# A graph network on one core: sort groups of 33 tiles in three bfloat16 parts in place of 16 tiles in float32, with the one-hots on VectorE

## The chip, the cores and the metric

One core of a Trainium2 chip runs the whole program. The metric is the device time of one execution in microseconds (us). Before the change it is 5637.0 us, the median of 3 runs (5636.84 to 5640.05).

## What is computed

6250 nodes of 256 numbers, and 206250 edges: 100000 random pairs, the same pairs reversed, and one self-loop for every node. The edges come sorted by `dst`.

```python
edge_index = stack([src, dst])
# layer 0: message passing, sums by dst
agg = segment_sum(concat([x[src], edge_attr_64]) @ W_message, dst)
h   = layer_norm(relu(agg) + x);  x1 = x + norm(x + mlp(h));  x1 = layernorm(x1)
# layer 1: attention, softmax and sums by src (tgt = src, nbr = dst)
h   = lrelu(x1 @ w_W + w_b);      edge_h = lrelu(edge_attr_128 @ ew_W + ew_b)
e   = concat([h[src], h[dst], edge_h]) @ a_W + a_b
alpha = softmax of e over the edges of one src
out = layernorm(x1 + lrelu(segment_sum(alpha * h[dst], src)))
```

Layer 0 needs the edges by `dst`, as they come. Layer 1 needs them by `src`, so the kernel sorts an edge's record (its key, which is neighbour and lane, and its logit r) into 49 buckets of 128 `src` nodes each.

## The kernel before

A tile is 128 edges, one in each partition; there are 1612 of them. A block is 128 nodes; there are `NB` = 49. `L` = 16 is the number of tiles in a sort group.

**Preparation.** VectorE (DVE) decodes the indices. Then it builds a one-hot of the buckets for each sort group (`here`, line 379) and TensorE (PE) counts with it how many edges each group sends to each bucket (`cnt_bc`). From the counts come the places of each group's records (`at_all`), and for each group the number of rounds of 128 records that its fullest bucket needs: `q_start` and `q_end` are the running sums of those rounds (lines 410 to 419). Line 420 compares the total with the number of groups `NS`, and line 422 makes `redo` out of it: 1 if the total is not above `NS`, and `NS` if it is.

**The pass loop** (lines 433 to 1105). The number of passes is the larger of `EP` = ceil(1612 / (2 * L)) = 51 and the sum over the blocks of the passes each needs at `SA` = 35 tiles. A pass does four things side by side, in an order written out by hand, at steps kk = 0 to 31:
- `edge`, 32 tiles: PE multiplies a 128-wide edge tile (`feats`) by `w_edge` (line 615, float32) and adds the bias (line 616, bfloat16); DVE reduces it to a logit in `r_cur` (line 926). Four PSUM banks are the ring between them.
- `add_rows`, 35 tiles: GpSimd (POOL) gathers rows of x by index (`rows`, line 584), and PE multiplies them by a one-hot of the local dst (`hot`, line 953), at line 630. POOL needs the indices in `picked`, which DVE copies at kk = 19 and kk = 31.
- the sort, two groups of 16 tiles. DVE finds the buckets (`find`, 880), counts them (`totals`, 889), scans (`scan`, 894), masks (`mask`, 899) and reduces to a rank within the bucket (`rank_of`, 904); it tags key and logit with the bucket one-hot (909, 915). ScalarE (ACT) turns the rank into a one-hot slot (`slots`, 749 and 753, two instructions for |rank - i| and relu(1 - that)). PE multiplies (`sort`, 649, float32): `tagged` is the stationary operand of 2 * 49 columns and `slot` the moving one of 128. The result holds 128 record places for each bucket, and POOL writes it to DRAM (line 576). A record whose rank is over 128 has no slot and is not in it.
- the node work of the block that the last pass finished.

**The redo stage** (lines 1109 to 1263) is for the records that have no slot. It runs over `redo` groups, and in each over the rounds `q_start` to `q_end`. For a group, DVE runs `find`, the cast `hb`, scan, mask, rank and both tags again in float32, each waiting for the one in front of it (1165 to 1177), with the triangle matmul on PE (1204) in between. For a round, DVE makes the slots (1187) and lowers the ranks by 128, PE sorts (1211), ACT copies and POOL writes 128 more places of each bucket (1251). The next round's slots wait for the sort in front of them. With `redo` = 1 it runs group 0 alone, which changes nothing in the result.

**The attention stage** (lines 1269 to 1536) reads the sorted records back and gathers the neighbours' rows, and a last stage normalizes and writes out.

Of the kernel before, what the change touches and what calls it, by code (L numbers as in the profile page):

```python
# [30 lines left out]
L = 16  # L31
EB = 4
SUMS = (5, 5, 5, 4, 4, 4, 4, 4)
# [10 lines left out]
def sizes(n_nodes, n_edges):  # L44
# [3 lines left out]
    passes = max(-(-used // (2 * L)), 2)  # L48
    tiles = (passes + 2) * 2 * L
# [6 lines left out]
def build(nc, a, n_nodes, n_edges):  # L56
# [16 lines left out]
    N2 = 2 * NB  # L73
# [6 lines left out]
    with ExitStack() as top:  # L80
# [30 lines left out]

        iota = sb("iota", [P, P])
# [14 lines left out]
        below_bf = sb("below_bf", [P, P], BF16)  # L127
        ones_bf = sb("ones_bf", [P, P], BF16)
        iota_one = sb("iota_one", [P, P])
        iota_b = sb("iota_b", [P, NB])  # L130
# [5 lines left out]
        key = sb("key", [P, NT], F32, mid)  # L136
# [4 lines left out]
        block_i = sb("block_i", [P, NPM + 1], I32, early)  # L141
        tile_i = sb("tile_i", [P, NPM], I32, early)
        edges_i = sb("edges_i", [P, NPM], I32, early)
        base_go = sb("base_go", [P, NPM, 2], BF16, early)

        with ExitStack() as ctx:
# [4 lines left out]
            here = [sb(f"here{b}", [P, L, NB], BF16, ctx) for b in range(2)]  # L151
# [89 lines left out]
            def _(pe):  # L241
# [7 lines left out]
                for g in range(NS):  # L249
# [4 lines left out]
                    for t in range(L):  # L254
                        ins = nc.tensor.matmul(bank[:, at:at + NB], ones_bf[:], here[g % 2][:, t, :], start=(t == 0), stop=(t == L - 1))
# [14 lines left out]
            def _(dve):  # L270
# [25 lines left out]
                link(v.tensor_copy(iota_b[:], iota_i[:, 0:NB]))  # L296
                link(v.tensor_scalar(iota_one[:], iota[:], 1.0, None, ALU.add))
                link(v.tensor_tensor(pick[:], ident[:, 0:NB], ident[:, NB:N2], ALU.add))
                link(v.tensor_scalar(upper_half[:], lane[:], float(NB), float(SPAN), ALU.is_ge, ALU.mult))
# [34 lines left out]
                link(v.tensor_copy(hi_f[:, 0:NT], hi_i[:]))  # L334
                link(v.tensor_scalar(dst_i[:], dst_i[:], NB * P - 1, None, ALU.min))
                link(v.tensor_tensor(key[:], dst_i[:], low_i[:], ALU.add))
# [26 lines left out]
                link(v.tensor_scalar(edges_i[:], gnum_c[:, 0:NPM], float(EP + 1), None, ALU.min))  # L363
# [5 lines left out]
                link(v.tensor_copy(block_i[:], block_f[:]))  # L369
                link(v.scalar_tensor_tensor(jumps_p, gnum_c[:, 0:NPM], float(SA), jumps_p, ALU.mult, ALU.add))  # L370
                link(v.tensor_scalar(jumps_p, jumps_p, begin[:, 0:1], float(USED), ALU.add, ALU.min))
                link(v.tensor_copy(tile_i[:], jumps_p))
# [60 lines left out]
        with ExitStack() as ctx:  # L433
# [19 lines left out]
            feats = sb("feats", [P, 2 * EB * P], F32, ctx)  # L453
            unused = sb("unused", [P, EB, D + 2], BF16, ctx)
            a_relu = sb("a_relu", [P, D + 2], F32, ctx)
            r_cur = [sb(f"r_cur{u}", [P, L], F32, ctx) for u in range(2)]
            hf = sb("hf", [P, NB, L + 1], F32, ctx)
            keep = sb("keep", [P, NB, L + 1], BF16, ctx)
            hb = [sb(f"hb{u}", [P, L, NB], BF16, ctx) for u in range(2)]
            tot = sb("tot", [P, NB], BF16, ctx)  # L460
            upto = sb("upto", [P, NB, L + 1], F32, ctx)
            mine = sb("mine", [P, L, NB], F32, ctx)
            rank = [sb(f"rank{u}", [P, L], F32, ctx) for u in range(2)]
            slot = [sb(f"slot{u}", [P, L, P], F32, ctx) for u in range(2)]
            tagged = [sb(f"tagged{u}", [P, L, 2, NB], F32, ctx) for u in range(2)]
# [15 lines left out]
            x1_cur = sb("x1_cur", [P, D], F32, ctx)  # L481
# [13 lines left out]
                "picked_ready", "tot_ready", "base_ready", "rel_ready", "go_ready", "keyed")}  # L495
# [7 lines left out]
            SORT, S_PS = banks[4][0:N2, 0:P], banks[5][:, 0:W0]  # L503
# [13 lines left out]
            def block_at(eng, p):  # L517
                return eng.value_load(block_i[0:1, bass.ds(p, 1)], min_val=0, max_val=NB)
# [1138 lines left out]
```

## Time and profile before

| | us |
|---|---|
| median of 3 runs | 5637.0 |
| the profiled execution's own time | 5640.4 |
| its span, first to last instruction | 5638.6 |
| preparation and weights | 0 to about 250 |
| pass loop, 51 passes and the last block | about 250 to 3132 |
| redo stage | 3132 to 3159 |
| attention and output | 3159 to 5639 |

Line numbers in rows are those of the kernel before. PEld is a weight load of TensorE. A float32 matmul is two records. PEclk is the granted clock of TensorE: 1.00 is 2.4 GHz and 0.50 is 1.2 GHz. A row of a timeline gives the start in us, the time taken in us, the engine, the line, the operation and its output and inputs; "x32" is a number of instructions merged into the row, and the brackets hold the idle time of the engine before it and what ended it.

### The profile page before, as it was taken

How to read it: one execution, taken by the hardware profiler on the slowest of the kernel's cores; microseconds unless marked ns; L12 is line 12 of the kernel's file. 1: busy time of each engine (PE TensorE's matmuls, PEld its weight loads, DVE VectorE, ACT ScalarE, POOL GpSimd, SP SyncE). 2: the span in 40 equal slices, each digit the busy share in tenths (PEclk: the TensorE clock that was granted, in tenths of full speed). 3: DMA queues.
4: the chain of work that ended last, by engine and by line, in shares of the span. 5: the costliest groups of instructions: out<-in, count | busy, mean ns of one | idle time of the engine just before them, and what ended most of it. 6: DMA issues, size and time to landing. Idle time of an engine off the chain costs nothing. (4 is left out here: it accounts for less than half of the span.)

```text
span 5638.6 us, 102903 instructions
## 1 busy us (share of the span) xinstructions
PE 4341.5 (77%) x22059; PEld 3300.8 (59%) x22060; DVE 3988.7 (71%) x11897; ACT 2352.9 (42%) x6372; POOL 3739.7 (66%) x3669
## 2 busy tenths in 40 slices
PE   5499999999999999999998376777667676666730
PEld 3377777777777777777776255555555555555520
DVE  8777777777777777777776466666666666666666
ACT  0144444444444444444443144444444444444433
POOL 0277777777777777777774377777777777777730
PEclk9699999999999999999998689888888888888875
DMA  1255555555555555555555344444444444444420
GB/s 40 63 161 147 153 150 152 152 150 152 149 152 148 153 147 155 147 154 149 150 152 98 100 105 106 104 105 105 103 105 104 106 106 105 104 104 104 106 60 31
DMA packets 571900, 682.45 MB, mean 121 GB/s; under 512 B 367828, under 2 KB 402942, under 8 KB 571612
## 3 DMA queue, kind: packets, MB, share of 16 engines
q0 software_dynamic: 173520, 471.96, 32.3%
q1 hardware_dynamic: 383372, 196.39, 13.2%
q10 hardware_dynamic: 14976, 13.69, 0.7%
q8 instruction: 18, 0.29, 0.0%
q14 instruction: 14, 0.11, 0.0%
HBM read 653.36 MB, written 27.45 MB: 121 GB/s over the span
## 5 line engine op out<-in xcount | busy, mean ns | idle before, releaser
L584 POOL DMA_INDIRECT rows<-in_x,picked x1785 | 1962.8, 1100 | 735.1 <-issue 530.5
L1372 POOL DMA_INDIRECT nbr<-nodetab,nbr_idx x1760 | 1665.8, 946 | 594.4 <-issue 524.8
L1402 PE MATMUL bank<-nbr,w 128*128 128x258 f32 x3520 | 1126.1, 475 | 187.8 <-ACT w L1448 187.0
L630 PE MATMUL bank<-rows,hot 128*128 128x320 f32 x3570 | 1241.8, 447 | 6.5 <-DMA rows<-in_edge 5.6
L615 PE MATMUL bank<-w_edge,feats 128*128 128x258 f32 x3264 | 1034.5, 401 | 178.2 <-DVE unused L926 162.4
L1434 ACT ACTIVATE w<-off,logit 128x128 f32<-128x128 bf16 x1760 | 562.0, 390 | 1190.7 <-DVE logit L1487 1113.8
L1402 PEld LDWEIGHTS bank<-nbr,w 128*128 128x128 f32 x3520 | 773.2, 230 | 424.2 <-ACT w L1448 295.2
L926 DVE SCALAR_TENSOR_TENSOR unused<-bank,a_relu 128x258 bf16<-128x258 f32 x1632 | 670.7, 420 | 306.1 <-PE bank L616 289.3
L630 PEld LDWEIGHTS bank<-rows,hot 128*128 128x128 f32 x3570 | 592.9, 199 | 253.9 <-issue 41.0
L615 PEld LDWEIGHTS bank<-w_edge,feats 128*128 128x128 f32 x3264 | 544.4, 198 | 300.7 <-DVE unused L926 181.6
L1393 PE MATMUL bank<-ident,w 128*128 128x128 f32 x1760 | 310.8, 303 | 520.5 <-ACT w L1434 518.4
L749 ACT ACTIVATE slot<-iota_one,rank 128x128 f32<-128x128 f32 x1632 | 520.4, 392 | 181.5 <-DVE rank L904 145.7
L649 PEld LDWEIGHTS bank<-slot,tagged 128*98 128x98 f32 x3296 | 464.0, 169 | 163.6 <-issue 19.6
L1393 PEld LDWEIGHTS bank<-ident,w 128*128 128x128 f32 x1760 | 205.9, 153 | 598.5 <-issue 315.5
L649 PE MATMUL bank<-slot,tagged 128*98 128x128 f32 x3296 | 505.0, 277 | 6.3 <-issue 6.3
L1511 DVE TENSOR_TENSOR w<-w,bank 128x512 f32<-128x512 f32 x440 | 301.5, 685 | 234.4 <-PE bank L1385 226.2
L1492 DVE TENSOR_REDUCE best<-bank 128x1 f32<-128x512 f32 x440 | 303.4, 689 | 221.6 <-PE bank L1393 218.8
L616 PE MATMUL bank<-b_parts,ones_bf 128*128 128x258 bf16 x1632 | 460.0, 282 | 0.0
L1481 DVE TENSOR_SCALAR off<-iota_bf,lane_f 128x128 bf16<-128x128 bf16 x1760 | 339.7, 269 | 1.5 <-issue 1.4
L953 DVE TENSOR_TENSOR hot<-iota,rel 128x512 f32<-128x512 f32 (+1 forms) x410 | 301.4, 735 | 0.1
L1448 ACT ACTIVATE w<-w 128x512 f32<-128x512 f32 x440 | 272.0, 618 | 63.3 <-DVE w L1511 62.0
L1521 DVE SCALAR_TENSOR_TENSOR o_all<-o_all,decay,bank 128x258 f32 x440 | 212.5, 483 | 98.2 <-issue 91.7
(296 smaller groups left out, 5091.4 us busy)
## 6 DMA issues: line engine op xcount, KB each, us to landing
feats<-in_edge SPq DMA_DIRECT2D x408, 256.0 KB, 2.8
rows<-in_edge SPq DMA_DIRECT2D x255, 128.0 KB, 3.0
rows<-in_x,picked POOLq DMA_INDIRECT x1785, 3.3
nbr<-nodetab,nbr_idx POOLq DMA_INDIRECT x1760, 2.8
rows<-in_edge SPq DMA_DIRECT2D x153, 160.0 KB, 3.2
nbr_idx<-nbr_all SPq DMA_DIRECT2D x440, 2.0 KB
nodetab<-tab ACTq DMA_DIRECT2D x52, 129.0 KB
x_blk<-in_x SPq DMA_DIRECT2D x52, 128.0 KB, 2.2
```

The source lines that it names most:

```text
L584: pool.indirect_dma_start(out=rows[:, s, 0:D], out_offset=None, in_=a["x"], in_offset=bass.IndirectOffsetOnAxis(ap=picked[h][:, s:s + 1].b ...
L615: mm(y, feats[:, f0 * P:(f0 + 1) * P], w_edge[:], start=True, stop=False)
L616: mm(y, ones_bf[:], b_parts[:], start=False, stop=True).then_inc(o["y_ready"], 1)
L630: ins = mm(S_PS, hot[j % HR][:, s - STARTS[j], :], rows[:, s, :], start=(s == 0), stop=(s == SA - 1), skip_group_check=True)
L649: ins = mm(SORT, tagged[u][:, t, :, :].rearrange("p f b -> p (f b)"), slot[u][:, t, :], start=(t == 0), stop=(t == L - 1), skip_group_chec ...
L749: ins = s.activation(slot[u][:, t, :], iota_one[:], ACT.Abs, bias=rank[u][:, t:t + 1], scale=-1.0)
L926: v.scalar_tensor_tensor(unused[:, k % EB, :], banks[k % EB][:, 0:D + 2], 0.0, a_relu[:], ALU.max, ALU.mult, accum_out=r_cur[u][:, k:k + 1 ...
L1372: pool.indirect_dma_start(out=nbr[:, u * GC + k, :], out_offset=None, in_=nodetab, in_offset=bass.IndirectOffsetOnAxis(ap=nbr_idx[u][:, k: ...
L1393: ins = nc.tensor.transpose(T_PS[u % 2][:, k * P:(k + 1) * P], w[:, u * GC + k, :], ident[:])
L1402: ins = mm(O_PS[u % 2][:, 0:HW], w[:, u * GC + k, :], nbr[:, u * GC + k, :], start=(k == 0), stop=(k == GC - 1))
L1434: ins = s.activation(w[:, u * GC + k, :], off[:, u * GC + k, :], ACT.Identity, bias=logit[u][:, k:k + 1])
L1481: v.tensor_scalar(off[:, u * GC + k, :], iota_bf[:], lane_f[:, bass.ds(tile0(i, u) + k, 1)], MASKED, ALU.not_equal, ALU.mult)
```

## The change

`L` becomes 33 and a pass has one sort group of 33 tiles; `EP` is ceil(1612 / 33) = 49. The edge features come in chunks of 4 tiles and one of 5. The sort's operands are bfloat16: the key is kept in three bfloat16 parts and the logit is split into three, so `tagged` has 3 * 2 * 50 = 300 columns and is now the moving operand, with `slot` (128 columns) the stationary one. ACT copies the sorted 128 x 300 to SBUF and three matmuls with `ident_bf` add the parts and turn them into rows. The slots move from ACT to one DVE instruction of 33 x 128 elements. One-hots, masks and tags on DVE have 16-bit operands written in pairs, so that each innermost step is one. `totals` is three foldings, and five small matmuls take the place of the triangle's one. The redo stage keeps float32 and its order, with 33 tiles in a group and one more step that adds the three parts of the key.

```diff
-L = 16
+L = 33
+CHUNKS_IN = (4, 4, 4, 4, 4, 4, 4, 5)
...
-    passes = max(-(-used // (2 * L)), 2)
-    tiles = (passes + 2) * 2 * L
+    passes = max(-(-used // L), 2)
+    tiles = (passes + 2) * L
...
+        def in_pairs(t):
+            return t.rearrange("p t (c w) -> p t c w", w=2)
+        def over_pairs(two, wide):
+            return two.unsqueeze(2).to_broadcast([P, two.shape[1], wide // 2, 2])
...
-        key = sb("key", [P, NT], F32, mid)
+        key = sb("key", [P, 3, NT], BF16, mid)
...
-                    v.tensor_tensor(here[g % 2][:], hi_f[:, g * L:(g + 1) * L].unsqueeze(2).to_broadcast([P, L, NB]),
-                                    iota_b[:].unsqueeze(1).to_broadcast([P, L, NB]), ALU.is_equal).then_inc(here_ready, 1)
+                    v.tensor_tensor(in_pairs(here[g % 2][:]), pairs_over(iota_b[:], L),
+                                    over_pairs(hi_two[:, g * L:(g + 1) * L, :], NBP), ALU.is_equal).then_inc(here_ready, 1)
...
-                    gathers(p, 0)
-                    write(p * 2)
-                    gathers(p, 1)
-                    write(p * 2 + 1)
+                    write(p)
+                    gathers(p, 0)
+                    gathers(p, 1)
...
-                    mm(TRI, below_bf[:], tot[:], start=True, stop=True).then_inc(o["tri_ready"], 1)
+                    for n in range(4):
+                        mm(TRI, below_bf[:], fold[:, :, n], start=(n == 0), stop=False)
+                    mm(TRI, below_bf[:], hf[:, :, L], start=False, stop=True).then_inc(o["tri_ready"], 1)
...
-                        ins = mm(SORT, tagged[u][:, t, :, :].rearrange("p f b -> p (f b)"), slot[u][:, t, :], start=(t == 0),
+                        ins = mm(SORT, slot[:, t, :], tagged[:, t, :, :, :].rearrange("p n f b -> p (n f b)"), start=(t == 0),
...
+                def turn_rows(w):
+                    pe.wait_ge(o["packed"], w + 1)
+                    for n in range(3):
+                        ins = mm(TURNED, sorted_bf[:, n, :], ident_bf[:], start=(n == 0), stop=(n == 2), skip_group_check=True)
+                    ins.then_inc(o["turned"], 1)
...
-                    for t in range(c * EB, (c + 1) * EB):
-                        ins = s.activation(slot[u][:, t, :], iota_one[:], ACT.Abs, bias=rank[u][:, t:t + 1], scale=-1.0)
-                    ins = s.activation(near, near, ACT.Relu, bias=1.0, scale=-1.0)
+                def slots(p):
+                    wait_alone(dve, (o["ranked"], p * 2 + 2), (o["sorted"], p + 1))
+                    v.tensor_tensor(in_pairs(slot[:]), pairs_over(one_up[:], L), over_pairs(rank_two[:], P), ALU.is_equal
+                                    ).then_inc(o["slot_ready"], 1)
...
+                def body(p, e, tile):
+                    at = e * TILES
+                    split_logits(p, at)
+                    for kk in range(TILES):
+                        edge(p, kk)
+                        if kk < 3:
+                            tag_logits(p, kk)
+                        if kk == 5:
+                            find(p, at)
+                        if 7 <= kk < 10:
+                            totals(p, kk - 7)
+                        if kk == 10:
+                            key_pairs(p, at)
+                        if kk == 11:
+                            place(p, e)
+                        if 12 <= kk < 15:
+                            tag_keys(p, kk - 12)
+                        if kk == 15:
+                            scan(p)
+                        if kk == 16:
+                            mask(p)
+                        if 17 <= kk < 19:
+                            fold_blocks(p, kk - 17)
+                        if kk == 19:
+                            rank_of(p)
+                        if kk == 20:
+                            rank_pairs(p)
+                        if kk == 22:
+                            slots(p)
...
-                NG_STEPS = 7
+                NG_STEPS = 8
...
-                    step(v.tensor_tensor(tagged[:, :, 0, :], hb[:], key[:, tiles].unsqueeze(2).to_broadcast(cells), ALU.mult))
+                    step(v.tensor_reduce(key_now[:], key[:, :, tiles].rearrange("p n t -> p t n"), AX.X, ALU.add))
+                    step(v.tensor_tensor(tagged[:, :, 0, 0:NB], hb[:], key_now[:].unsqueeze(2).to_broadcast(cells), ALU.mult))
```

## Rows read from the trace of the kernel before

**Rows 1.** The page, part 1: busy time and its share by engine.
```profile
PE 4341.5 (77%) x22059; PEld 3300.8 (59%) x22060; DVE 3988.7 (71%) x11897; ACT 2352.9 (42%) x6372; POOL 3739.7 (66%) x3669
```
**Rows 2.** Windows by stage: bounds, length, busy by engine, granted clock, DMA share, GB/s.
```profile
250.00:3090.00 2840.00, 2655.11 (x14018) 2014.05 (x14016) 2162.71 (x6264) 1282.15 (x3160) 2056.31 (x1884) 0.96 0.56 149
3132.00:3160.00 28.00, 7.32 (x48) 6.98 (x48) 11.83 (x13) 0.27 (x1) 4.72 (x9) 0.56 0.01 3
```
**Rows 3.** One line, once a pass: min/median/max ns, first and last start.
```profile
L961 DVE SCALAR_TENSOR_TENSOR s_cur<-s_cur,go,bank x51: 546/548/549, 305.5 to 3091.6; 128x320 f32<-128x320 f32 x51
```
**Rows 4.** Groups of POOL, 250 to 3090: busy, mean ns | idle before, releasers.
```profile
L584 POOL DMA_INDIRECT rows<-in_x,picked x1781 | 1957.0, 1099 | 705.0 <-issue 529.6 <-DVE picked L934 175.2 <-PE bank L630 0.3
L576 POOL DMA_INDIRECT recs<-out_rows,at_now x103 | 100.6, 976 | 74.2 <-DVE at_now L921 43.1 <-issue 31.1
```
**Rows 5.** Timeline of PE at the start of one pass.
```profile
2737.43 1.16 PE L615 MATMUL bank<-w_edge,feats 128*128 128x258 f32 x2 [3.32 <-DVE unused L926]
...
2742.14 0.60 PE L615 MATMUL bank<-w_edge,feats 128*128 128x258 f32 x2
2742.58 0.27 PE L616 MATMUL bank<-b_parts,ones_bf 128*128 128x258 bf16 x1
2742.69 0.70 PE L630 MATMUL bank<-rows,hot 128*128 128x320 f32 x2
2743.23 0.60 PE L649 MATMUL bank<-slot,tagged 128*98 128x128 f32 x4
2743.67 0.60 PE L615 MATMUL bank<-w_edge,feats 128*128 128x258 f32 x2
```
**Rows 6.** Windows of that stretch, for the granted clock behind the engines' busy times.
```profile
2734.00:2737.40 3.40, 0.11 (x1) 0.00 (x0) 2.69 (x12) 0.33 (x2) 2.79 (x3) 1.00 0.76 202
2739.00:2741.00 2.00, 2.00 (x6) 1.30 (x5) 1.94 (x7) 1.57 (x5) 1.72 (x1) 0.52 0.29 90
```
**Rows 7.** DVE by form, 250 to 3090: count | busy us, mean ns | idle.
```profile
L894 DVE TENSOR_TENSOR_SCAN upto<-keep,hf 128x833 f32<-128x833 bf16 x102 | 194.6, 1908 | 0.0
L904 DVE TENSOR_REDUCE rank<-mine 128x16 f32<-128x784 f32 x102 | 98.3, 964 | 0.1
```
**Rows 8.** The line of `here` with its forms.
```profile
L379 DVE TENSOR_TENSOR here<-hi_f,iota_b x106: 965/975/977, 72.6 to 172.7; 128x784 bf16<-128x784 bf16 x106
```
**Rows 9.** Timeline of DVE in the preparation: one cast, one reduction over all groups.
```profile
25.12 0.96 DVE L328 CAST dst_f<-dst_i 128x1647 f32<-128x1647 int32 x1
...
175.05 9.30 DVE L384 TENSOR_REDUCE cnt<-cnt_bc 128x49 f32<-128x5194 f32 x1 [1.38 <-ACT cnt_bc L266]
```
**Rows 10.** Timeline of the redo stage, all engines.
```profile
3136.32 0.85 DVE L1168 CAST hb_again<-hf_again 128x784 bf16<-128x784 f32 x1 [0.89 <-DVE hf_again L1165]
3137.22 0.71 PEld L1204 LDWEIGHTS bank<-hb_again,below_bf 128*128 128x128 bf16 x16 [11.33 <-DVE hb_again L1168]
...
3138.52 1.89 DVE L1171 TENSOR_TENSOR_SCAN upto_again<-keep_again,hf_again 128x833 f32<-128x833 bf16 x1
3140.52 1.54 DVE L1173 TENSOR_TENSOR mine_again<-upto_again,hb_again 128x784 f32<-128x784 f32 x1
...
3142.65 0.26 POOL L1244 TENSOR_SCALAR any_left<-rem 128x1 f32<-128x1 f32 x1 [7.05 <-issue]
...
3145.74 0.19 POOL L1249 CAST at_again<-at_f 128x1 int32<-128x1 f32 x1
3145.89 2.29 DVE L1187 TENSOR_TENSOR slot_again<-iota_one,rank_again 128x2048 f32<-128x2048 f32 x1 [0.36 <-DVE tagged_again L1177]
...
3148.31 6.47 PE L1211 MATMUL bank<-slot_again,tagged_again 128*98 128x128 f32 x32 [10.24 <-DVE slot_again L1187]
...
3156.05 1.18 POOL L1251 DMA_INDIRECT recs<-rows_again,at_again  x1 [10.12 <-ACT rows_again L1224]
```
**Rows 11.** Windows inside that sort, columns as in rows 2.
```profile
3152.00:3154.00 2.00, 2.00 (x12) 2.00 (x11) 0.00 (x0) 0.00 (x0) 0.00 (x0) 0.51 0.00 0
3154.00:3155.00 1.00, 0.78 (x7) 0.57 (x6) 0.00 (x0) 0.11 (x1) 0.00 (x0) 1.00 0.00 0
```

More of the change, by code:

```diff
@@ L150, in build @@
             low_i = sb("low_i", [P, NT], I32, ctx)
-            here = [sb(f"here{b}", [P, L, NB], BF16, ctx) for b in range(2)]
+            here = [sb(f"here{b}", [P, L, NBP], BF16, ctx) for b in range(2)]
+            hi_two = sb("hi_two", [P, NT, 2], BF16, ctx)
             cnt_bc = sb("cnt_bc", [P, NS, NB], F32, ctx)
@@ L254, in _ @@
                     for t in range(L):
-                        ins = nc.tensor.matmul(bank[:, at:at + NB], ones_bf[:], here[g % 2][:, t, :], start=(t == 0), stop=(t == L - 1))
+                        ins = nc.tensor.matmul(bank[:, at:at + NB], ones_bf[:], here[g % 2][:, t, 0:NB], start=(t == 0), stop=(t == L - 1))
                     ins.then_inc(counted, 1)
@@ L502, in build @@
             ND, YT = banks[7][:, 0:D], banks[7][:, D:2 * D]
[L503 to L507 removed]
+            SORT, TURNED, S_PS = banks[4][:, 0:3 * N2], banks[4][0:N2, 3 * N2:3 * N2 + P], banks[5][:, 0:W0]
+            assert 3 * N2 + P <= 512
+            Y0, LOG0, SUM0 = 2 * EB, EB, NB_SUMS
+            TILES = L
+            ENDS = [sum(CHUNKS_IN[:c + 1]) for c in range(len(CHUNKS_IN))]
+            CHUNK = [c for c, n in enumerate(CHUNKS_IN) for _ in range(n)]
+            HALF = max(CHUNKS_IN)
+            assert ENDS[-1] == TILES and len(CHUNKS_IN) == NB_SUMS
             STARTS = [sum(SUMS[:j]) for j in range(NB_SUMS)]
             BATCH = [j for j, n in enumerate(SUMS) for _ in range(n)]
[L510 removed]
+            FIRST, LAST = 0, 29
             SUM_AT = [FIRST + s * (LAST - FIRST + 1) // SA for s in range(SA)]
@@ new lines, in rank_of, with rank_pairs @@
+                def rank_of(p):
+                    wait_alone(dve, (o["masked"], p * 3 + 3))
+                    with nc.allow_low_precision(reason="one whole number; those over 128 only have to stay over it"):
+                        v.tensor_reduce(rank[:], upto[:, 0:LEFT, 1:L + 1].rearrange("p b t -> p t b"), AX.X, ALU.add
+                                        ).then_inc(o["ranked"], 1)
+                def rank_pairs(p):
+                    wait_alone(dve, (o["ranked"], p * 2 + 1))
+                    v.tensor_copy(rank_two[:], rank[:].unsqueeze(2).to_broadcast([P, L, 2])).then_inc(o["ranked"], 1)
@@ L1087, in _ @@
                 one_hot(0, 1)
-                find(0, 0, 0)
-                totals(0)
-                scan(0, 0)
-                mask(0, 0)
-                rank_of(0, 0)
                 n = count_of(dve)
@@ L1097, in _ @@
                     count[0] = 0
-                    body(p, 0, e, tile)
-                    body(p, 1, e, tile)
+                    body(p, e, tile)
                 e = edges_at(dve, n)
-                tag_logits(n * 2, 1, e * TILES)
-                place(n * 2, e * 2)
+                split_logits(n, e * TILES)
+                for m in range(3):
+                    tag_logits(n, m)
+                place(n, e)
                 count[0] = 0
```

350 lines of the change are left out of this document (179 added, 171 removed).

## The prediction

> **What bounds the kernel now.** I read the busy shares first [rows 1]: no engine is near the span, so the stages must be read apart. The windows by stage [rows 2] show the pass loop with PE busy 2655 of 2840 us, at a clock of 0.96. One line that runs once a pass gives its period: (3091.6 - 305.5) / 50 = 55.7 us [rows 3], 51 times, 2841 us in all. Within a pass PE runs without a gap except at the start, where it waits 3.32 us for DVE's logits and then works at the low clock until about 2741.1, that is 3.7 us of work at half speed, 1.8 us lost [rows 5, 6]. So PE's work at the full clock is 55.7 - 3.3 - 1.8 = 50.6 us. POOL is as close: 35 gathers of 1.10 + 0.30 us (529.6 / 1781 is its own issue time), 49.0 us, and two writes of 0.98 + 0.30, 51.6 in all [rows 4]; it waits 3.5 us a pass for `picked`. DVE is busy 2163 / 51 = 42.4 us [rows 2]. PE and POOL share the bound, and DVE's backlog at the turn of the pass makes the rest.
>
> The last view is the one that decides here: the redo stage, 3132 to 3160, 28 us [rows 2]. Its sort appears once, with x32 records, 16 float32 tiles [rows 10]. So it ran one group and one round, as it does when no bucket of a group holds over 128 records. That holds for a group of 16 tiles: 2048 edges sorted by dst bring 2048 / 49 = 42 random records to a bucket, and the self-loops of about 62 nodes fall in the bucket of the same nodes. Counted over the inputs that the reference draws, the fullest bucket of the 101 groups with edges holds 62 to 120.
>
> **The pass loop.** A pass takes 33 tiles, but the block list sets the count: of the 49 blocks, one touches 36 tiles by the same count, over `SA` = 35, so 50 passes follow (51 before, from `EP`).
> - PE: the sort's 32 tiles go at 0.22 us each, 7.0 us (four records in 2743.67 - 2743.23 = 0.44 [rows 5]). The new sort is bfloat16 with 300 moving columns; the nearest row is the bfloat16 bias matmul, 258 columns in 0.11 us, so 0.13 each, 33 of them, 4.2 us. One more edge tile costs 0.55 (2742.14 to 2742.69), the turned rows and the five small triangle matmuls about 0.4 at the issue of such rows. PE has 50.6 - 7.0 + 4.2 + 0.55 + 0.4 = 48.8 us.
> - POOL: one write less, 49.0 + 1.3 = 50.3 us.
> - DVE: an instruction costs 0.16 us and 1.04 ns an element at one element a cycle, of which 0.08 lies beside its neighbour (0.964 us for 784 [rows 7], 2.29 for 2048 [rows 10]). Five instructions of 784 elements a group at 0.88, the scan at 1.82 and the transposed mask at 1.45 go, twice, 15.3 us, with small copies 15.6. New are six tags of 1650 elements, the slots of 4224, find and mask of 1617, foldings of 784, 392, 196, 792 and 396, the scan of 1666 (3.55 by rows 7, 2.08 ns an element), the strided rank 0.7, the pairs and the split logits about 1.4, one edge 0.35. No row shows a two-input instruction of the new form. Its bounds are one element a cycle, as the tag-like `here` has it with bfloat16 and a step of zero (0.975 us for 784 [rows 8]), and two, as the cast of 1647 in 0.96 us has it [rows 9]. I take two, as the rewriting gives all operands 16 bits and an innermost step of one, which `here` lacks: tags 5.6, slots 2.3, find and mask 1.9, foldings 1.8. The new work is 17.4 us and DVE has 42.4 - 15.6 + 17.4 = 44.2 us; at one element a cycle it has 10.4 more, 54.6.
>
> The bound is then POOL, 50.3 us. Before, the pass stood 4.1 us over POOL's 51.6. The scan, mask and rank no longer run in the last steps of a pass, so the wait at its start should shrink, while steps 12 to 22 get fuller for DVE (about 20 us of its work against some 13 of PE's). I take 52.5 us a pass: 50 * 52.5 = 2625, 216 less than 2841. The ends are 50.3 (326 less) and 60 (54.6 and the old wait, 160 more). The slots leave ACT, which is off the path either way.
>
> The Trainium skill's rule on this is in "VectorE: DVE Perf Modes", the perf-mode tier table: `tensor_tensor` with 16-bit SBUF operands of step one runs at two elements a cycle, and never at four. By it DVE has the 44.2 us; by the row at one element a cycle it would have 54.6. No run here shows a `tensor_tensor` at two.
>
> **Preparation.** 106 groups become 51. The reductions over `cnt_bc`, 9.30 us [rows 9] and three of about 5.6, shrink to 0.48: 13.5 less. Building `here` is held by 1683 small matmuls of PE in place of 1696 instead of by 106 * 0.95 us [rows 8], no more than 8 less. The first sort group in front of the loop goes; pairs and key parts come. I take 20 less together, between 0 and 35.
>
> **The redo stage.** 33 tiles are 4224 edges: 4224 / 49 = 86 records in a bucket at random, and now the self-loops of 128 nodes, nearly all in one or two buckets. Counted over the reference's inputs, the fullest bucket of the 49 groups with edges holds 156 to 232: over 128 in every one. Each needs two rounds, the two empty groups one: 100 rounds, against `NS` = 51, so `redo` is 51 and the whole stage runs over again, in series. The pass loop's cheap new sort does not replace it, as ranks over 128 get no slot there.
> - A group, at 16 tiles: from the cast at 3136.32 to the slots at 3145.89, 9.57 us [rows 10]. The part that grows with the elements is 0.69 for the cast, 0.75 for the triangle, 1.73 for the scan, 1.38 for the mask, and 0.81 for the rank and each of two tags (as rows 7 have it), 7.0 us; times 33 / 16 it is 14.4. The rest, 2.6, stays, and the step that adds the key's parts is 0.4: 17.4 us. The find in front runs beside the sort of the round before.
> - A round: the slots are 4224 elements, 0.16 + 4.39 = 4.55 us. The sort waits for them, and the next slots for the sort. Its 32 records took 6.47 us: about 25 in 5.7 us at the low clock, 0.226 each, the last 7 at the full one, 0.11 [rows 10, 11]. PE stood idle before it, and here it will be idle for 4.6 us before each sort; in the pass loop 3.3 us of idleness were followed by the low clock [rows 5, 6]. So 66 records take 5.7 + 41 * 0.11 = 10.1 us. With 0.15 between, a round is 14.8.
> - The copy on ACT and the write on POOL (issued 1.3 us after the sort's end at 3154.8, and over by the stage's end at 3159 [rows 10]) lie beside the next round's slots and sort, and the copy may be a round late; POOL's six small steps, 3142.65 to 3145.93, 3.3 us [rows 10], fit too.
> - 51 * 17.4 + 100 * 14.8 = 887 + 1480 = 2367 us, 25 for loop heads and 5 for the larger memsets: 2397. The 27 us of before go: 2370 more.
>
> The attention stage has the same records in another order, so it stays.
>
> **The sum** against the profiled execution's own 5640.4: 5640.4 - 216 - 20 + 2370 = 7774 us. The median before is 3.4 below that execution, so 7770.
>
> **The rivals.**
> - The redo stage stays at one group: the counts would have to leave every bucket of every group at 128 or less, so that the rounds are no more than 51. Then the loop's gain is all there is: 5637 - 236 = 5401 us, faster. For it speaks that the sort in the loop was rewritten as if it were the one that counts; against it the self-loops, which alone fill the 128 places of an aligned group. The point where it turns is one group with a second round beyond the empty ones. 0.04.
> - The sort of each round stays at the low clock: 66 * 0.226 = 14.9, 4.8 more a round, 8250 us. 0.13. The opposite, a full clock from the first record: 66 * 0.11 = 7.3, 7490 us; the idle time speaks against it. 0.07.
> - VectorE's new forms run at one element a cycle: DVE bounds the pass at about 60 us, 375 more than forecast, 8145 us. 0.12.
> - POOL bounds the round. The 7.05 us that it stood idle in this stage before its steps [rows 10], with no releaser shown, the steps' 3.3, and 4 to 5 from the sort's end to the landing make 15; if none of it overlaps the slots' 4.55 us, a round is 19.6, 4.8 more, 8250 us. 0.07. "SBUF — State Buffer" of the Trainium skill, under who interferes with whom, has a VectorE instruction with two SBUF inputs hold off a GpSimd one that reads SBUF; by it the slots' 4.55 us would push POOL's steps back each round. No row here isolates that.
> - No change within what can be told: 0.01.
>
> **How the numbers follow.** The forecast has 0.56. A measurement of this kernel tells about 0.2% from no change. Faster is the first rival, 0.04; same 0.01; slower the rest, 0.95. The range takes in the full clock case near its centre and most of the low clock one: 7450 to 8200.
>
> **What would show it.** The redo stage from about 2900 to 5300 us of the span, with 51 casts `hb_again` and 100 sorts of 66 records, the slots at 4.5 us each and the period of two slots at 14.8 (7.3, 10.1 or 14.9 of it the sort). In the loop, the period of `s_cur` near 52.5, 50 times and one; `slot` near 2.4 us and a tag near 1.0 (4.6 and 1.9 if at one element a cycle); POOL without a wait for `picked`. A redo stage of under 50 us would prove the first rival; a pass over 56 us, the third.

## The result, and the profile after

The changed kernel takes 8096 us (median of 8 runs, 8088.6 to 8099.4) beside 5637.2 for the kernel before (8 runs, 5633.2 to 5640.1): 1.436 times the time, with an interval of 1.434 to 1.438. It is 326 us over the forecast of 7770 and within its range of 7450 to 8200.

The page's busy times, then windows by stage (bounds, length, busy by engine, granted clock, DMA share, GB/s): the pass loop and the redo stage.

```profile
PE 5272.4 (65%) x28909; PEld 4074.5 (50%) x28910; DVE 5364.0 (66%) x12780; ACT 1630.9 (20%) x4303; POOL 4298.1 (53%) x4375
...
250.00:3150.00 2900.00, 2536.89 (x12420) 1767.57 (x12419) 2189.28 (x6448) 528.43 (x981) 1868.40 (x1758) 0.96 0.53 141
...
3189.00:5611.00 2422.00, 1044.12 (x8283) 1017.89 (x8283) 1390.28 (x662) 26.61 (x100) 703.20 (x802) 0.68 0.01 2
```

The second window answers to the 28 us of [rows 2]: the redo stage takes 2422 us in place of about 27, and that is the result. The span grew by 2464.7 us (8103.3 against 5638.6): +2395 in this stage, +57 ahead of it, where a gain of 236 was forecast, and +12 in attention.

Three lines by source, with min/median/max ns and the first and last start: the take-over of the sums, once a pass, and the cast and the slots of the redo stage.

```profile
L1029 DVE SCALAR_TENSOR_TENSOR s_cur<-s_cur,go,bank x50: 546/547/549, 256.0 to 3144.4; 128x320 f32<-128x320 f32 x50
...
L1242 DVE CAST hb_again<-hf_again x51: 3182/3187/3189, 3196.3 to 5571.9; 128x1617 bf16<-128x1617 f32 x51
...
L1262 DVE TENSOR_TENSOR slot_again<-iota_one,rank_again x100: 4557/4559/4560, 3215.2 to 5590.8; 128x4224 f32<-128x4224 f32 x100
```

There are 50 passes, 51 groups and 100 rounds, as counted. But a pass takes (3144.4 - 256.0) / 49 = 58.95 us, where 52.5 were forecast and [rows 3] had 55.7.

The timeline of one group of the redo stage (start us, time taken, engine, line, operation; brackets: idle time of the engine before it, and what ended it), which answers to [rows 10]:

```profile
4002.38 1.37 POOL L1319 TENSOR_SCALAR any_left<-rem 128x1 f32<-128x1 f32 x1 [1.95 <-issue]
...
4009.26 3.19 DVE L1242 CAST hb_again<-hf_again 128x1617 bf16<-128x1617 f32 x1 [5.60 <-PE bank L1286]
...
4013.99 3.63 DVE L1245 TENSOR_TENSOR_SCAN upto_again<-keep_again,hf_again 128x1666 f32<-128x1666 bf16 x1
4017.73 3.18 DVE L1247 TENSOR_TENSOR mine_again<-upto_again,hb_again 128x1617 f32<-128x1617 f32 x1
4018.09 2.86 POOL L1319 TENSOR_SCALAR any_left<-rem 128x1 f32<-128x1 f32 x1 [0.37 <-POOL rem L1310]
...
4027.66 4.56 DVE L1262 TENSOR_TENSOR slot_again<-iota_one,rank_again 128x4224 f32<-128x4224 f32 x1 [0.34 <-DVE tagged_again L1252]
4032.34 10.23 PE L1286 MATMUL bank<-slot_again,tagged_again 128*100 128x128 f32 x66 [18.81 <-DVE slot_again L1262]
4042.69 4.56 DVE L1262 TENSOR_TENSOR slot_again<-iota_one,rank_again 128x4224 f32<-128x4224 f32 x1 [10.18 <-PE bank L1286]
4043.82 4.40 POOL L1326 DMA_INDIRECT recs<-rows_again,at_again  x1 [21.12 <-ACT rows_again L1299]
4047.38 9.56 PE L1286 MATMUL bank<-slot_again,tagged_again 128*100 128x128 f32 x66 [4.80 <-DVE slot_again L1262]
4057.05 3.19 DVE L1242 CAST hb_again<-hf_again 128x1617 bf16<-128x1617 f32 x1 [5.62 <-PE bank L1286]
4058.17 1.09 POOL L1326 DMA_INDIRECT recs<-rows_again,at_again  x1 [4.91 <-ACT rows_again L1299]
```

Read it as a ring: the slots wait for the sort, the sort for the slots, and the next group's cast for the last sort. Cast to slots is 18.4 us, the first round 15.03 (4027.66 to 4042.69), the second 14.36 (to 4057.05).

DVE's sort work in the pass loop by form (count | busy us, mean ns | idle), with the logit and the two groups of PE that wait most and the gathers of POOL:

```profile
L926 DVE TENSOR_TENSOR_SCAN upto<-keep,hf 128x1666 bf16<-128x1666 bf16 x49 | 177.5, 3623 | 0.0
L984 DVE TENSOR_TENSOR tagged<-hb,r_two 128x1650 bf16<-128x1650 bf16 x150 | 151.8, 1013 | 0.1
L955 DVE TENSOR_TENSOR slot<-one_up,rank_two 128x4224 bf16<-128x4224 bf16 x49 | 115.3, 2353 | 0.0
L974 DVE TENSOR_TENSOR r_rest<-r_cur 128x33 f32<-128x33 f32 x50 | 9.8, 195 | 84.7 <-issue 84.2 <-DVE unused L994 0.5
...
L661 PE MATMUL bank<-rows,hot 128*128 128x320 f32 x3434 | 1228.5, 452 | 130.6 <-DVE s_cur L1029 130.5
L646 PE MATMUL bank<-w_edge,feats 128*128 128x258 f32 x3243 | 1040.1, 406 | 174.7 <-DVE unused L994 174.7
L681 PE MATMUL bank<-tagged,slot 128*128 128x300 bf16 x1618 | 271.2, 291 | 53.9 <-issue 52.3
...
L616 POOL DMA_INDIRECT rows<-in_x,picked x1709 | 1801.2, 1054 | 929.7 <-issue 463.4 <-PE bank L661 436.5 <-DVE picked L1002 14.9
```

A tag is 1.01 us and the slots 2.35, as forecast at two elements a cycle. So the cheap forms are there, and still the pass is long: PE stood still 363 us in this window (2900 - 2536.9), 7.4 a pass. 131 of them are waits for `s_cur`, 175 waits for a logit, and 52 stand in front of the sort, put down to issue; in the pass before the one below, that wait is 1.18 us and ends at 2740.19, 0.1 us after DVE's last tag of the logits (2739.08 and 1.01). So in these passes DVE is behind all three. POOL waits for PE and not for `picked` (14.9 us in all), so it is not the bound.

Where those waits lie in one pass, from the timelines of PE and DVE around steps 20 to 22 and the turn; of DVE the last rows of one node's norms, the slots, the take-over and the first step of the next pass are shown:

```profile
2773.43 0.70 PE L646 MATMUL bank<-w_edge,feats 128*128 128x258 f32 x2 [0.74 <-DVE unused L994]
2779.24 1.23 PE L646 MATMUL bank<-w_edge,feats 128*128 128x258 f32 x2 [2.83 <-DVE unused L994]
2792.24 2.50 PE L661 MATMUL bank<-rows,hot 128*128 128x320 f32 x4 [2.65 <-DVE s_cur L1029]
...
2775.91 0.18 DVE L1042 BATCH_NORM_AGGREGATE mv<-stats 128x2 f32<-128x6 f32 x1
2776.13 0.43 DVE L994 SCALAR_TENSOR_TENSOR unused<-bank,a_relu 128x258 bf16<-128x258 f32 x1
2776.48 2.35 DVE L955 TENSOR_TENSOR slot<-one_up,rank_two 128x4224 bf16<-128x4224 bf16 x1
2778.76 0.42 DVE L994 SCALAR_TENSOR_TENSOR unused<-bank,a_relu 128x258 bf16<-128x258 f32 x1
...
2791.37 0.55 DVE L1029 SCALAR_TENSOR_TENSOR s_cur<-s_cur,go,bank 128x320 f32<-128x320 f32 x1 [0.18 <-issue]
...
2794.43 0.20 DVE L974 TENSOR_TENSOR r_rest<-r_cur 128x33 f32<-128x33 f32 x1 [1.75 <-issue]
```

Windows of the same stretches, for the granted clock (the column before the last two):

```profile
2776.00:2779.20 3.20, 0.41 (x2) 0.00 (x0) 3.16 (x7) 0.29 (x1) 2.90 (x2) 0.90 0.33 88
2779.20:2785.40 6.20, 6.16 (x16) 4.16 (x17) 3.22 (x14) 0.37 (x1) 4.67 (x6) 0.50 0.52 136
...
2792.20:2795.00 2.80, 2.77 (x6) 1.89 (x7) 1.05 (x10) 1.21 (x1) 2.16 (x3) 0.51 0.84 232
```

At step 22 the slots are queued on DVE behind the norms of steps 20 and 21. DVE starts on logits at 2772.94, 2776.13 and 2778.76; PE has four banks ahead of them and runs dry, and then it works 6.2 us at 1.2 GHz. At the turn it happens again: the first row sums of the next pass wait 2.65 us for `s_cur`. Not every pass loses both: the loop's mean clock is 0.96.

### The profile page after: what moved, and what is told of

It is laid out like the page before. It is cut to its first block and busy times, and to the rows that moved or that the text cites. A ratio compares the mean times of both kernels' runs of the same rounds, so it can differ in the third digit from the quotient of the medians.

```text
span 8103.3 us, 122218 instructions
## 1 busy us (share of the span) xinstructions
PE 5272.4 (65%) x28909; PEld 4074.5 (50%) x28910; DVE 5364.0 (66%) x12780; ACT 1630.9 (20%) x4303; POOL 4298.1 (53%) x4375
## 5 line engine op out<-in xcount | busy, mean ns | idle before, releaser
L616 POOL DMA_INDIRECT rows<-in_x,picked x1750 | 1848.1, 1056 | 942.2 <-issue 475.6
L1286 PE MATMUL bank<-slot_again,tagged_again 128*100 128x128 f32 x6600 | 990.6, 326 | 1194.7 <-DVE slot_again L1262 1194.7
L1286 PEld LDWEIGHTS bank<-slot_again,tagged_again 128*100 128x100 f32 x6600 | 970.0, 211 | 1210.2 <-issue 1210.2
L646 PE MATMUL bank<-w_edge,feats 128*128 128x258 f32 x3300 | 1058.7, 406 | 178.6 <-DVE unused L994 178.6
L1326 POOL DMA_INDIRECT recs<-rows_again,at_again x100 | 271.3, 2713 | 1329.4 <-ACT rows_again L1299 1322.2
L994 DVE SCALAR_TENSOR_TENSOR unused<-bank,a_relu 128x258 bf16<-128x258 f32 x1650 | 691.0, 421 | 399.3 <-PE bank L647 380.7
L1262 DVE TENSOR_TENSOR slot_again<-iota_one,rank_again 128x4224 f32<-128x4224 f32 x100 | 455.8, 4558 | 516.6 <-PE bank L1286 499.0
L646 PEld LDWEIGHTS bank<-w_edge,feats 128*128 128x128 f32 x3300 | 583.6, 200 | 402.6 <-DVE unused L994 245.0
L1299 ACT COPY rows_again<-bank 100x128 f32<-100x128 f32 x100 | 26.6, 266 | 2393.1 <-PE bank L1286 2393.1
L1242 DVE CAST hb_again<-hf_again 128x1617 bf16<-128x1617 f32 x51 | 162.5, 3187 | 281.9 <-PE bank L1286 281.0
## 6 DMA issues: line engine op xcount, KB each, us to landing
feats<-in_edge SPq DMA_DIRECT2D x350, 256.0 KB, 3.0
```

Of the source, the lines that this page charges most:

```text
L616: pool.indirect_dma_start(out=rows[:, s, 0:D], out_offset=None, in_=a["x"], in_offset=bass.IndirectOffsetOnAxis(ap=picked[h][:, s:s + 1].b ...
L646: mm(y, feats[:, f0 * P:(f0 + 1) * P], w_edge[:], start=True, stop=False)
L994: v.scalar_tensor_tensor(unused[:, kk % EB, :], banks[kk % EB][:, 0:D + 2], 0.0, a_relu[:], ALU.max, ALU.mult, accum_out=r_cur[:, kk:kk + ...
L1262: v.tensor_tensor(slot[:], iota_one[:].unsqueeze(1).to_broadcast([P, L, P]), rank[:].unsqueeze(2).to_broadcast([P, L, P]), ALU.is_equal).t ...
L1286: ins = mm(SORT, tagged[:, t, :, :].rearrange("p f b -> p (f b)"), slot[:, t, :], start=(t == 0), stop=(t == L - 1))
```

## The experiments

Each is given with its ratio to the kernel before on the same chip. "After" is the changed kernel. The period is the time from one `s_cur` line to the next. The kernel before took 5637.2, 5644.4, 5644.8 and 5638.0 us on the four chips used, so a difference between two of them is good to some 10 us; numbers 1 to 4 share one chip, 5 to 7 another, 8 to 10 a third.

**1. The redo stage held at one group.**

```diff
-link(v.tensor_scalar(redo[:], over[:], float(NS - 1), 1.0, ALU.mult, ALU.add))
+link(v.tensor_scalar(redo[:], over[:], 0.0, 1.0, ALU.mult, ALU.add))
```

> The changed kernel with redo held at 1, so that the redo stage runs group 0 alone; the records of rank over 128 in all other groups are left out. If the redo stage is what the change costs, its 2422 us (3189 to 5611 in the trace of the changed kernel) shrink to one group of two rounds, 18.4 + 15.0 + 14.4 us and some 10 around it, and the time is 8096 - 2422 + 58 = 5732 us, 1.7% over the kernel before, because the pass loop, too, got slower (49 periods of 58.95 us against 50 of 55.7). If the loop had brought the gain that was forecast for it (52.5 us a pass), it would be near 5430 us. If the redo stage were a symptom and something else held the time, it would stay near 8096.

Measured: 5744.8 us, 1.018 (1.016 to 1.020), with a period of 58.8. The 50 further groups cost 8096 - 5745 = 2351 us, and without them (and without the records of rank over 128, which this kernel leaves out of all groups but the first) the change is still slower by 1.8%. So the redo stage is what made it slow, and the loop did not bring its 216 us either.

**2. The row sums moved back to steps 3 to 30.** This is an edit of the change that the prediction gave no price: the row sums now begin at step 0.

```diff
-FIRST, LAST = 0, 29
+FIRST, LAST = 3, 30
```

> The changed kernel with the 35 row sums at steps 3 to 30 again, as in the kernel before, in place of 0 to 29. Theory: PE waits 2.65 us at step 0 of each pass for s_cur, which VectorE adds only after the node table of step 30, and then works at the low clock, another 1.7 us; both go, 4.3 us a pass, so the period falls from 58.95 to about 54.6 us and the time to about 7880 us. Rival: VectorE is behind in any case at the turn of the pass, and PE waits the same time for its logits one step later, as before the change: period over 58, time over 8040 us.

Measured: 8118.6 us, 1.439 (1.437 to 1.442), period 59.2. The wait for `s_cur` is gone, and as much comes back as a wait for the logit. The two waits of PE in a pass are now:

```profile
2785.53 1.23 PE L646 MATMUL bank<-w_edge,feats 128*128 128x258 f32 x2 [3.87 <-DVE unused L994]
2798.10 0.70 PE L646 MATMUL bank<-w_edge,feats 128*128 128x258 f32 x2 [2.62 <-DVE unused L994]
```

So `s_cur` was only the name of what came last; DVE's backlog is behind both.

**3. The slots in three pieces at steps 24, 25 and 27**, behind the norms and apart from each other.

```diff
-                        if kk == 22:
-                            slots(p)
+                        if kk in (24, 25, 27):
+                            slots(p, (24, 25, 27).index(kk))
```

> The changed kernel with the slots in three instructions of 11 tiles at steps 24, 25 and 27 in place of one of 33 tiles at step 22. Theory: the slots' 2.35 us stand behind the norms of steps 20 and 21 and the scan of step 15, VectorE falls behind the four banks' ring, PE waits 0.74 + 2.83 us and then works at the low clock, some 3.0 us lost; moved to where VectorE waits for PE, they cost nothing, and the period falls from 58.95 to about 52.5 us, the time to about 7770 us. Rival: the wait only moves with the work, to steps 27 to 30: period over 57, time over 8000 us.

Measured: 7940.0 us, 1.407 (1.405 to 1.410), period (2979.5 - 251.1) / 49 = 55.7, 3.3 less than after. The long wait at step 22 splits into short ones, and the low clock behind it is gone (1.00 in the first window, against the 0.50 from 2779.20 on in the changed kernel):

```profile
2744.32 0.70 PE L646 MATMUL bank<-w_edge,feats 128*128 128x258 f32 x2 [0.75 <-DVE unused L998]
2747.85 0.70 PE L646 MATMUL bank<-w_edge,feats 128*128 128x258 f32 x2 [0.55 <-DVE unused L998]
...
2747.80:2752.00 4.20, 4.15 (x21) 3.04 (x22) 3.90 (x14) 0.37 (x1) 3.29 (x4) 1.00 0.45 125
250.00:2940.00 2690.00, 2459.48 (x12210) 1712.39 (x12211) 2136.35 (x6427) 522.47 (x967) 1947.01 (x1743) 0.97 0.57 150
```

I had expected the whole way to 52.5; it went half of it. Per pass, the waits for a logit fell from 3.6 to 1.6 us and the one in front of the sort from 1.1 to 0.3; the one for `s_cur` at the turn stayed (2.7 and 2.8). The run moves the slots and splits them at once, so it does not tell which of the two counts.

**4. Both moves together.**

> Both moves at once. If the two waits are separate, the period is bound by POOL's 35 gathers and one write (about 49.5 us of work) or PE's 48.0 us and comes to 50 to 51.5 us, the time to about 7690 us. If one wait takes the other's place, the period stays above 54 and the time above 7850 us.

Measured: 7911.0 us, 1.402 (1.399 to 1.404), period (2954.4 - 250.9) / 49 = 55.2. Over 7850, so the rival holds: once the slots are out of the way, moving the row sums brings 0.5 us a pass, and the turn keeps its wait under another name: first PE's two longest waits, then what DVE does during the second of them.

```profile
2834.64 0.70 PE L646 MATMUL bank<-w_edge,feats 128*128 128x258 f32 x2 [1.60 <-DVE unused L998]
2845.85 1.01 PE L646 MATMUL bank<-w_edge,feats 128*128 128x258 f32 x2 [2.81 <-DVE unused L998]
...
2841.93 0.42 DVE L1091 TENSOR_TENSOR u<-bank,row_w_b 128x256 f32<-128x256 f32 x1
2844.43 0.55 DVE L1033 SCALAR_TENSOR_TENSOR s_cur<-s_cur,go,bank 128x320 f32<-128x320 f32 x1 [0.19 <-issue]
2845.38 0.41 DVE L998 SCALAR_TENSOR_TENSOR unused<-bank,a_relu 128x258 bf16<-128x258 f32 x1
2847.41 0.20 DVE L978 TENSOR_TENSOR r_rest<-r_cur 128x33 f32<-128x33 f32 x1 [1.61 <-issue]
```

PE waits from 2843.04 to 2845.85. In that time DVE has the node table of step 30 (L1091 to L1097, one after the other, 2841.93 to 2844.24), the take-over of the sums, and the last logits of the pass. The split of the logits, the first step of the next pass, comes at 2847.41, behind the wait.

**5. The kernel before, made to redo all its groups.** It prices the stage for 16 tiles, 106 groups of one round each.

```diff
-link(v.tensor_scalar(left[:], cnt_p[:], over[:, 0:1], None, ALU.mult))
-link(v.tensor_scalar(redo[:], over[:], float(NS - 1), 1.0, ALU.mult, ALU.add))
+link(v.tensor_copy(left[:], cnt_p[:]))
+link(v.tensor_scalar(redo[:], over[:], 0.0, float(NS), ALU.mult, ALU.add))
```

> The kernel before with redo held at NS, so that its redo stage runs all 106 groups of 16 tiles with one round each, on top of the unchanged pass loop. If the redo stage is priced rightly by its parts (a group 9.57 us from cast to slots, slots 2.3, sort 6.5, 0.2 between: 18.6 us), 105 groups more cost 1950 us and the time is about 7590 us. Rival: GpSimd's chain bounds a round (7.05 us idle, 3.3 us of small steps, 4 to 5 us for the write, 15 us and more with contention): 20 us or over a group, 7740 us or over.

Measured: 7448.0 us, 1.319 (1.317 to 1.321). The 105 more groups cost 1803 us (5644.8 before on this chip), 17.2 each where I expected 18.6:

```profile
4004.48 0.85 DVE L1168 CAST hb_again<-hf_again 128x784 bf16<-128x784 f32 x1 [2.05 <-PE bank L1211]
...
4013.77 2.29 DVE L1187 TENSOR_TENSOR slot_again<-iota_one,rank_again 128x2048 f32<-128x2048 f32 x1 [0.35 <-DVE tagged_again L1177]
4016.19 5.25 PE L1211 MATMUL bank<-slot_again,tagged_again 128*98 128x128 f32 x32 [10.22 <-DVE slot_again L1187]
4021.55 0.85 DVE L1168 CAST hb_again<-hf_again 128x784 bf16<-128x784 f32 x1 [2.03 <-PE bank L1211]
```

The sort takes 5.25 us where [rows 10] had 6.47 for the same 32 records: about (5.25 - 3.52) / 0.116 = 15 of them at the pace of the low clock in place of 25. So the one sort that the trace of before shows was a dear sample. It also shows that the stage is dear with groups of 16 tiles too: 105 groups of one round cost 1803 us, where 50 groups of two rounds cost 2351. What the change did is to make all of it necessary.

**6. The tags and slots with an innermost step of zero** in one operand, the types unchanged.

```diff
-v.tensor_tensor(in_pairs(slot[:]), pairs_over(one_up[:], L), over_pairs(rank_two[:], P), ALU.is_equal
+v.tensor_tensor(slot[:], one_up[:].unsqueeze(1).to_broadcast([P, L, P]), rank_two[:, :, 0:1].to_broadcast([P, L, P]), ALU.is_equal
...
-v.tensor_tensor(in_pairs(tagged[:, :, n, 0, :]), in_pairs(hb[:]), over_pairs(key_two[:, n, :, :], NBP), ALU.mult)
+v.tensor_tensor(tagged[:, :, n, 0, :], hb[:], key_two[:, n, :, 0:1].to_broadcast([P, L, NBP]), ALU.mult)
```

> The changed kernel with the six tags and the slots reading their second operand with an innermost step of zero in place of pairs, all still bfloat16. Theory: such an instruction takes one element a cycle, a tag 1.88 us in place of 1.01 and the slots 4.56 in place of 2.35, 7.4 us more of VectorE a pass; as VectorE's backlog is what PE waits for, most of it shows, period about 65 us against 58.95 and time about 8400 us. Rivals: the step of zero makes no difference to the duration (1.01 and 2.35 us, time 8096); or it does, but VectorE has room and the period stays within 1 us.

Measured: 8576.7 us, 1.519 (1.516 to 1.521), period (3604.7 - 262.4) / 49 = 68.2. By form:

```profile
L984 DVE TENSOR_TENSOR tagged<-hb,r_two 128x1650 bf16<-128x1650 bf16 x144 | 269.6, 1873 | 0.0
...
L955 DVE TENSOR_TENSOR slot<-one_up,rank_two 128x4224 bf16<-128x4224 bf16 x48 | 218.5, 4553 | 0.0
```

1.013 becomes 1.873 and 2.353 becomes 4.553: two elements a cycle become one. The dispute that [rows 8] and [rows 9] left open is settled. "VectorE: DVE Perf Modes" of the Trainium skill, under "What auto-detection actually checks", asks for 16 bits and a step of one in every tensor for this form, and the trace agrees: (2353 - 1013) / 2574 = 0.52 ns for each further element with them, (4553 - 1873) / 2574 = 1.04 ns without. The second reading is in the period: 6 * 0.86 + 2.2 = 7.4 us more of DVE's work made a pass 9.3 us longer, where I had expected 65 us a pass and 8400 us. Work put onto DVE in this loop comes back on the pass in full and more, though DVE has some 14 us of idle time a pass (58.95 - 44.5).

**7. The kernel before, with its sort steps spread.** The second group's find, totals, scan, mask and rank, which stood in the last steps of a pass, go two or three steps earlier.

```diff
-                        if k == 11:
+                        if k == (11, 8)[u]:
...
-                        if k == 8:
+                        if k == (8, 6)[u]:
...
-                        if k == 5:
+                        if k == (5, 3)[u]:
...
-                        if k == 13:
+                        if k == (13, 10)[u]:
```

> The kernel before, with only the order of the second sort group's steps changed: find and totals at steps 19 and 20 in place of 21 and 22, its triangle on PE at 24 in place of 27, scan, mask and rank at 26 to 28 in place of 29 to 31. Theory: these 4.2 us of VectorE and the node table are what PE waits for at the turn of each pass (3.3 us, and 1.8 us of low clock behind it); taken away from there the period falls from 55.7 to 52 to 53 us, POOL's 51.6 being the next bound, and the time to about 5480 us. Rival: VectorE's backlog only comes earlier, and PE waits as long at steps 26 to 30: time within 20 us of 5637.

Measured: 5576.9 us, 0.988 (0.986 to 0.989), period (3022.6 - 301.4) / 50 = 54.4 against 55.7. It is faster than both kernels, by 68 us where I had expected some 160: neither the theory (5480) nor the rival (within 20 us of 5637) had it. The wait at the turn shrank from the 3.32 us of [rows 5], and did not vanish:

```profile
2781.10 0.70 PE L615 MATMUL bank<-w_edge,feats 128*128 128x258 f32 x2 [2.28 <-DVE unused L927]
```

**8. Both moves, and the redo stage held at one group.**

> The changed kernel with both moves (row sums at steps 3 to 30, slots in three pieces at steps 24, 25 and 27) and with redo held at 1, so that the records of rank over 128 in all groups but the first are left out. It tells what the 33-tile loop would be worth if the second rounds cost nothing. If the parts add up: 5745 for the loop as it was changed, less the 185 us that both moves gave, 5560 us, 1.5% under the kernel before. Rival: the gain of the moves depends on what follows, and it stays over 5620.

Measured: 5541.0 us, 0.983 (0.981 to 0.985), period 55.2. That is the most that this change's loop brought here, 1.7%, if the records over 128 cost nothing; number 7 had 1.2% from the order of the steps alone.

**9. Less of DVE's work ahead of the first logit of a pass.** On top of both moves, only a copy of the logits stands in front of it, and the split of the logits behind it.

> The changed kernel with both moves, and at the turn of a pass only a copy of the 33 logits and its fence in front of the first edge; the split into three parts comes behind that edge. Theory: with one sort group a pass, and so one logit buffer, the first edge must wait for the split (0.9 us) that nothing else covers; the copy leaves 0.4 of it, so the period falls by some 0.5 us, from 55.2 to 54.7, and the time from 7911 to about 7885 us. Rival: the wait at the turn is VectorE's table and sums alone: no change, within 10 us of 7911.

Measured: 7912.5 us, 1.404 (1.401 to 1.406), period 55.5, and the wait at the turn is still 2.8 us. No change against 7911.0, as the rival had it. The rows of number 4 show why: the split lies behind the wait, while the table and the sums fill it.

**10. The same thought on the kernel before:** number 7, with the tags of the logits behind step 1.

> The kernel before with the second sort group's steps moved earlier as in the run before_spread (5577 us), and the logit tags of each group behind step 1 in place of in front of step 0. Theory: the tags' 0.9 us stand between the last logits of a pass and the first of the next; PE's remaining wait of 2.28 us at the turn shrinks by that, and the period from 54.2 to 53.3, the time to about 5535 us. Rival: POOL, with 51.6 us of work and its waits for picked and for the sums, already holds the period: within 10 us of 5577.

Measured: 5569.5 us, 0.988 (0.987 to 0.990), period 54.3, the wait 2.3 us as in number 7. The two can't be told apart. Shortening what DVE does between the turn and the first logit did not shorten PE's wait there, in either kernel. The time is the one that the rival gave, but its reason, POOL, is not what the trace shows: PE waited for no gathered rows in that loop, and POOL waited 118 us for PE.

## Why the prediction came out as it did

**That the whole redo stage runs: right, and it carries the result.** The counts that the prediction drew from the reference's inputs were exact: 51 groups and 100 rounds. The stage took 2422 us where 2397 were forecast, and number 1 shows that without it 2351 us go.

**The price of a group: right by two errors that partly cancel.** 18.4 us against 17.4. The cast was scaled from 0.85 [rows 10] to 1.58 us and took 3.19, nearly twice the time for an element: 1.6 us too little. From the cast's end to the scan's start are 1.54 us (4012.45 to 4013.99) where 1.35 had been scaled up to 2.1: 0.6 too much. The scan (3.63) and the mask (3.18) scaled.

**The price of a round: right.** Slots 4.56 against 4.55; sorts 10.23 and 9.56 against 10.1 (its terms, 5.7 + 41 * 0.11, give 10.2); rounds 15.03 and 14.36 against 14.8. With 66 * 0.11 = 7.26 us at the full clock, the first sort had (10.23 - 7.26) / 0.116 = 26 records at the low one, the second 20. The rivals of one clock throughout (7.3 or 14.9) are both out, each at its place.

**That POOL bounds the round: wrong, though its mechanism is in the trace.** The write at 4043.82 lay beside the slots (4042.69 to 4047.25) and took 4.40 us; the same write beside a cast took 1.09. `any_left` took 2.86 us and ended with the mask, at 4020.95; another took 1.37 beside the one-hots of the next group; the shortest of the 100 took 0.26, as in [rows 10]. For `any_left` this agrees with what "SBUF — State Buffer" of the Trainium skill says under "Who interferes with whom": a VectorE instruction with two SBUF inputs contends with a GpSimd one that reads SBUF. For the write, which is a DMA issue, the same section points the other way (a probe saw none stalled beside a `tensor_tensor`); the 4.40 us against 1.09 do not bear that out here, though no run isolates it. But POOL was busy 703 us in the stage, 7.0 a round, with over 14 us to do it in, so the rival's condition, that nothing of it overlaps, did not hold: DVE's second slots start 0.12 us after the sort's end and wait for no one else.

**VectorE's forms at two elements a cycle: right**, by the tag's 1.01 and the slots' 2.35 us; number 6 shows the other rate. DVE had 2189 us in the window, 2189.3 / (2900 / 58.95) = 44.5 us a pass, forecast 44.2 (the items of its new work add up to 17.6, not 17.4).

**The pass at 52.5 us: the step that failed.** By the windows' busy times, with the share that the clock takes off ((1 - 0.96) of the length, an estimate that takes PE as busy whenever the clock is low), a pass is made of:

| us a pass | PE's work at full clock | PE stands | low clock | period |
|---|---|---|---|---|
| before | 49.8 | 3.6 | 2.2 | 55.7 |
| forecast | 48.8 | 3.7 together | | 52.5 |
| after | 49.2 | 7.4 | 2.4 | 58.95 |
| number 3 | 49.2 | 4.8 | 1.7 | 55.7 |
| number 4 | 49.0 | 4.5 | 1.7 | 55.2 |

(After: 2900 us are 49.2 passes; (2536.9 - 0.04 * 2900) / 49.2 = 49.2. Before by [rows 2]. Number 4: PE busy 2469.6 of 2690 us at a clock of 0.97. The clock has two digits, so its column is good to 0.3 us.) PE's work was sized to 1%, in part by luck: the prediction started from 50.6 us, taken from one pass, and took off 1.8; by this reckoning it was 49.8 and fell by 0.6. What failed is the sentence that "the wait at its start should shrink, while steps 12 to 22 get fuller for DVE": the second half of it was known and had no price. In the order written out by hand, steps 12 to 22 hold the scan (3.62), the foldings, the rank, the norms and the slots (2.35), about 20 us of DVE's work against 13 of PE's by the prediction's own count, and a ring of four banks does not bridge 7 us. Time that PE stands there isn't made up: from 2782 to 2789 it is DVE that waits for PE, 4.2 us in three waits (0.58, 2.13, 1.51). The mis-sized term is 49 * (58.95 - 52.5) = 316 us of the 326. Moving the slots alone gave about half of it back, 156 us (8096.0 - 7940.0). The edit `FIRST, LAST` had no price in the prediction either; number 2 prices it at nothing, or slightly in favour of the change. Nor was POOL, at 50.3 us, the bound that the prediction took it for: in number 4 its gathers, issue and write fill 50.5 of 55.2 us, and PE's row sums waited 0.0 us for them.

**Preparation: the gain was 48 us where I said 20, at most 35.** The loop's first edge matmul starts at 199.3 us, before at 246.9. `here` took 101 us for 106 groups [rows 8] and takes 55.5 for 51, from 79.3 to 134.8, 1.02 us each. I had allowed 8 less, as if PE could not take its small matmuls faster than the 101 / 1696 = 0.060 us of before; it took them at 55.5 / 1683 = 0.033. These 28 us are of the other sign and hide a part of the error in the loop. The 25 us more in the redo stage and the 12 us more in attention, which no run here explains, add to it: 316 - 28 + 25 + 12 = 325.

**The other rivals.** That the redo stage stays at one group is out. "A pass over 56 us" was named as the sign of slow DVE forms; it came true with fast forms, so that sign did not tell the two apart: the form's own row does (2.35 against 4.55).

**What stays open.** In number 4 a pass still stands 6.2 us over PE's work, of which 2.8 us are the wait at the turn. It survives a shorter DVE prologue (9, 10) and an earlier scan (7). The trace of number 4 has the node table and the take-over of the sums in it, and so has that of number 7; no run moved the table, so that it can be moved with profit is not shown. The 1.7 us a pass (84.2 / 50) that DVE idles ahead of its first step, put down to issue, lie behind the wait (2845.79 to 2847.41, where PE works again from 2845.85), so they don't cause it. A loop of 33 tiles whose redo keeps groups of 16, or makes two rounds cheap, was not tried.

## What to carry to other kernels

When a group that feeds a fixed number of places is made larger, count its fullest place on the real inputs before anything else; here 128 places met 156 to 232 records in every group with edges, and an exception path of 27 us became 30% of the run. Totals by engine forecast a pass only if the work is evenly spread: compare, step by step, the busy engine's work with what the ring of buffers can bridge, and don't queue a long instruction right behind a chain of dependent ones (number 3). A wait's name says who was last, not who was late: take it away alone and it comes back under the next name, as in numbers 2 and 4.

## What the runs showed of the hardware that I had not expected

- A cast from float32 to bfloat16 is 0.85 us for 784 elements [rows 10] and 3.19 for 1617. Its input steps by one row of `hf_again`, 68 bytes in the first and 136 in the second: 1.1 ns an element against 2.0. That the step is the cause was not tested.
- The return to the full clock did not come at a fixed record. In sorts of the same form about 25, 15, 26 and 20 records ran at the low pace (the one of before, number 5, and the two rounds of after).
- PE waited 2.65 us at 2789.6 to 2792.2 and worked at 0.51 behind it; in number 3 a wait of 2.76 us at the same place had none, with PE at 1.00 on both sides:

```profile
2703.32 1.34 PE L661 MATMUL bank<-rows,hot 128*128 128x320 f32 x4 [2.76 <-DVE s_cur L1033]
...
2700.00:2703.30 3.30, 0.56 (x3) 0.14 (x2) 2.59 (x13) 0.39 (x2) 2.39 (x4) 1.00 0.74 196
2703.30:2706.00 2.70, 2.68 (x12) 2.00 (x13) 1.10 (x10) 1.19 (x1) 2.09 (x3) 1.00 0.85 213
```

The same wait at a turn of a pass can so cost 2.7 us or 4.0 (2.65, and 2.8 us at half speed), and one pass of a trace is not enough to price it.
